# Index scores of four tiles instead of six made one batch further ahead, in a fused attention and feed-forward kernel

**Trace summary.** One profiled execution on the slowest core, in us unless ns is written; L12 is line 12 of the kernel. 1 busy time (PEld: TensorE's weight loads), 2 busy tenths in 40 slices (PEclk: granted clock), 3 DMA queues, 4 the chain that ended last, 5 costly groups with the idle time before them and its releaser, 6 DMA issues. The chain is left out here.

```text
span 780.6 us, 16194 instructions
## 1 busy us (share of the span) xinstructions
PE 622.0 (80%) x6116; PEld 250.3 (32%) x6116; DVE 494.0 (63%) x1188; ACT 494.8 (63%) x748; POOL 312.1 (40%) x392
## 2 busy tenths in 40 slices
PE   4768658753288896888989988888998989859996
PEld 2333223321132222232322323322223223237774
DVE  6438498999428598555779968679996000033441
ACT  2467557531256686677778877878887898814442
POOL 4336536422559683668462677463000000010110
PEclk9889688885578999898999999999999999959999
DMA  4213622242100308122134230321335522021310
GB/s 126 67 42 105 168 79 95 81 125 78 42 2 1 83 2 138 35 73 58 52 72 123 52 82 8 103 58 37 73 82 113 131 70 50 2 79 51 88 55 28
DMA packets 32415, 54.81 MB, mean 70 GB/s; under 512 B 3248, under 2 KB 22608, under 8 KB 29264
## 3 DMA queue, kind: packets, MB, share of 16 engines
q1 hardware_dynamic: 31760, 51.66, 25.3%
q0 software_dynamic: 576, 2.10, 0.9%
HBM read 38.51 MB, written 15.20 MB: 69 GB/s over the span
## 5 line engine op out<-in xcount | busy, mean ns | idle before, releaser
L1148 ACT ACTIVATE probs<-ps_s 128x1024 f32<-128x1024 f32 (+3 forms) x352 | 268.5, 818 | 39.5 <-PE ps_s L1034 38.0
L343 DVE MAX8 best<-index 128x8 f32<-128x256 f32 (+7 forms) x256 | 180.5, 746 | 13.0 <-DVEq L201 13.0
L346 DVE MATCH_REPLACE8 index<-best,index 128x256 f32<-128x256 f32 (+7 forms) x256 | 188.1, 742 | 0.0
L1050 PE MATMUL ps_o<-probs,v_op 128*9 128x512 f32 (+3 forms) x1536 | 163.1, 498 | 7.4 <-ACT out_t L1155 5.4
L1030 PE MATMUL ps_s<-hidden_t,identb 64*64 64x512 bf16 (+3 forms) x1408 | 122.4, 346 | 31.1 <-ACT probs L1148 27.3
L263 PE MATMUL dots_ps<-idx 64*128 64x512 f32 (+3 forms) x384 | 97.6, 588 | 38.9 <-ACT relu L274 31.9
L1034 PE MATMUL ps_s<-q_op,k_op 51*64 51x512 bf16 (+3 forms) x1408 | 118.1, 332 | 0.0
L274 ACT ACTIVATE relu<-dots_ps 128x1024 f32<-128x1024 f32 (+3 forms) x96 | 78.0, 813 | 59.9 <-PE dots_ps L263 49.8
L322 POOL TENSOR_TENSOR index<-index,relu 128x512 f32<-128x512 f32 (+3 forms) x108 | 109.6, 1015 | 9.0
L1265 DVE RECIPROCAL recip<-ps_t 128x16 f32<-128x16 f32 x32 | 8.1, 254 | 137.0 <-PE ps_t L1065 128.5
L1030 PEld LDWEIGHTS ps_s<-hidden_t,identb 64*64 64x64 bf16 x1408 | 41.1, 106 | 149.0 <-ACT probs L1148 87.1
(11 more groups left out here) (93 smaller groups left out, 703.7 us busy)
## 6 DMA issues: line engine op xcount, KB each, us to landing
q_op<-q_parts SPq DMA_DIRECT2D x32, 192.0 KB
k_op<-k_parts SPq DMA_DIRECT2D x32, 192.0 KB
index_rows<-kept SPq DMA_DIRECT2D x6, 768.0 KB, 3.8
q_op<-q_parts SPq DMA_DIRECT2D x32, 128.0 KB
k_op<-k_parts SPq DMA_DIRECT2D x32, 128.0 KB
q_parts<-parts SPq DMA_DIRECT2D x8, 384.0 KB, 2.7
k_parts<-parts SPq DMA_DIRECT2D x8, 384.0 KB, 2.7
idx<-index_rows SPq DMA_DIRECT2D x6, 512.0 KB, 5.8
```

Of the source, the lines that this page charges most:

```text
L343: chain.mark(nc.vector.max(self.best[:, e], scores))
L346: chain.mark(nc.vector.match_replace(scores, self.best[:, e], scores, TAKEN))
L1050: last = nc.tensor.matmul(ps_o[VW * hl:VW * hl + DK + 1, t0 - BANK * g:BANK], v_op[:, b % 2, j, HL * hg + hl, :], probs[:, k % PB, hl, 0:w ...
L1148: nc.scalar.activation(probs[:, k % PB, 2 * p:2 * p + 2, 0:wd], pair_banks[(2 * k + p) % banks][:, :, 0:wd], ACT.Exp, scale=LOGIT_SCALE).t ...
```

**Timings so far.**

| | us |
|---|---|
| median of three runs | 786.29 |
| the profiled execution | 782.42 |
| its span | 780.6 |
| TensorE (PE) busy | 622.0 (80%) |
| VectorE (DVE) busy | 494.0 (63%) |
| ScalarE (ACT) busy | 494.8 (63%) |
| GpSimd (POOL) busy | 312.1 (40%) |
| mean granted TensorE clock | 0.908 |

**Task.**

```python
# x: (4, 1024, 128); 16 heads of 8; 4 index heads of 64; TOP_K = 64
iq = (x @ iq_w.T).reshape(B, S, IDX_HEADS, IDX_DIM)
ik = x @ ik_w.T
iw = x @ iw_w.T
dots = jnp.einsum('bthd,bsd->bths', iq, ik)
index_scores = jnp.sum(jax.nn.relu(dots) * iw[..., None], axis=2)
masked_scores = jnp.where(causal[None], -1000000000.0, index_scores)
_, top_idx = jax.lax.top_k(masked_scores, TOP_K)
bias = jnp.where(top_mask[:, None], 0.0, NEG_INF)      # top_mask: True at top_idx
logits = jnp.einsum('bhtd,bhsd->bhts', Q, K) / jnp.sqrt(jnp.float32(D_K)) + bias
out = jnp.einsum('bhts,bhsd->bhtd', jax.nn.softmax(logits, axis=-1), V)
...
x = x + attn(layernorm(x)); x = x + ffn(layernorm(x))
```

**Modification.** Batch b + 2 gets the scores of its first four tiles (8 chunks) in phase b instead of six (16 chunks), and batch b + 1 those of tiles 4 to 7 (16 chunks) in its own preceding phase instead of tiles 6 and 7 (8 chunks). The chunks of `BEHIND` are laid out over the first 0.54 of a phase's work (before: 0.40), those of `AHEAD` from 0.66 to 0.97 (before: 0.62 to 0.98 in phase 0 and 0.54 to 0.98 in phase 1). In steps: in phases 1 and 2 the `BEHIND` chunks stood behind steps 0 to 17 and now stand behind steps 0 to 24. The first `AHEAD` chunk stood behind step 29 in phase 0 and step 25 in phase 1, and now stands behind step 31 in both. The chunks of batch 1 in phase 0 stay where they are. In phase 1 the sync engine now copies the index operands of batch 3 when it comes to head group 2, as in phase 0, instead of head group 1.

```diff
--- before.py
+++ after.py
@@ -86,8 +86,8 @@
 NEXT_TURNS = {41: 0, 43: 1}
 TURNS = {0: (2, 3), 1: (4, 5)}
 FIRST_AT = {0: range(0, 1), 1: range(1, 3), 2: range(3, EARLY)}
-AHEAD = [c for c, chunk in enumerate(CHUNKS) if chunk[0] < 6]
-BEHIND = [c for c, chunk in enumerate(CHUNKS) if chunk[0] >= 6]
+AHEAD = [c for c, chunk in enumerate(CHUNKS) if chunk[0] < 4]
+BEHIND = [c for c, chunk in enumerate(CHUNKS) if chunk[0] >= 4]
 
 
 def turned_blocks(v):
@@ -154,8 +154,8 @@
     return out
 
 
-BEHIND_AT = laid_out(BEHIND, 0.0, 0.40)
-AHEAD_AT = [laid_out(AHEAD, 0.62, 0.98), laid_out(AHEAD, 0.54, 0.98)]
+BEHIND_AT = laid_out(BEHIND, 0.0, 0.54)
+AHEAD_AT = laid_out(AHEAD, 0.66, 0.97)
 
 
 def chunks_of(b, k):
@@ -166,7 +166,7 @@
     else:
         out = [(b + 1, c) for c in BEHIND_AT[k]]
     if b + 2 < B:
-        out += [(b + 2, c) for c in AHEAD_AT[min(b, 1)][k]]
+        out += [(b + 2, c) for c in AHEAD_AT[k]]
     return out
 
 
@@ -937,7 +937,7 @@
                     if maxima:
                         for g in range(GROUPS):
                             load_maxima(b, hg, g)
-                    if index and hg == (1 if b else 2):
+                    if index and hg == 2:
                         next_index(b + 2)
                     if hg + 2 < HG or more:
```

**Estimate beforehand.** The prediction took PE to bound the kernel where the change acts, with ACT close behind. Its terms summed as 786.3 + 8 - 8 - 5 + 2, about 783 us, with a range of 773 to 795 us.

**Effect.** Run time went down by 1.3%.

The changed kernel took 775.09 us (median of four runs, 770.99 to 778.37) against 786.68 us for the kernel before (median of four, 780.88 to 787.42). The ratio of the runs is 0.9873, with a 95% interval of 0.9833 to 0.9913: the medians lie 11.6 us apart, the ratio gives 10 us, and the interval 7 to 13 us. The prediction was 783 us with a range of 773 to 795, and within 1% as its likeliest case; the measured time lies in the range, near its lower end, and in the case "faster by over 1%", which had a chance of 0.25.

A forecast was written before the change was run, and what follows sets the result against it.

The forecast's parts named there:

- within 1%: Whole kernel: the changed time stays within 1% of the kernel before; chance 0.52.
- faster by over 1%: Whole kernel: the change makes it faster by more than 1%; chance 0.25.
- PE bounds the later phases, and eight chunks are worth about 8 us there: Second and third phases: PE busy 107.7 of 121 and 94.7 of 105 us; the moved chunks priced at about 8 us.
- The first phase is 8 us shorter by the chunks, and the third 8 us longer, and these cancel: First and third phases: eight chunks leave the one and enter the other, some 8 us each way.
- The two later steps hide most of the 7 us wait, about -5 us: First phase: first next-next-batch chunk comes two attention steps later, hiding most of PE's index operand wait, about -5 us.
- The copies, moved later in the second phase, cost +2 us of new wait: Second phase: index copies move from after step 17 to after step 24, seven steps remain; estimated +2 us wait.
- The way to slower: Both later phases: VectorE's selection ends after PE, GpSimd's two-chunk buffer holds PE; 5 us each, 794 us.
- a net of -3 us: Whole kernel: terms +8 - 8 - 5 + 2 on 786.3 us, giving about 783 us.

**Why the prediction was right in direction and too small in size.**

The main cause: in the kernel before, the first attention phase carried two stalls that its other phases did not have, and the change took away the whole of one (GpSimd's backlog at the end of the phase) and part of the other (PE's wait for the index operands, 7.0 us, now 2.5 us). With the index operands copied ahead of the head group's, and nothing else changed, that phase fell from 163.1 to 154.7 us. With GpSimd's additions for the eight moved chunks left out, and nothing else, it fell to 160.0 us. With both it fell to 151.5 us, and the kernel took 774.36 us with all chunks in place. That this is level with the 775.09 us of the changed kernel shows that the stalls are large enough for the gain, but not that the gain is made up alike: the one kernel loses all of the index wait, the other only a part. Moving the chunks of the last batch alone, between two phases without such stalls, gave no gain (ratio 1.0035, interval 0.9995 to 1.0076).

The ledger of the first phase, which became 15.7 us shorter: 0.9 us lie ahead of the first changed instruction and are scatter. Eight chunks at 7.2 us, the mean of what the last batch's chunks gave in the second phase and cost in the third, go to the third phase and come back as a cost of 7.0 us there. The later start of the first chunk gave 2.5 us: put back alone, it made the phase 149.9 us long. GpSimd's backlog at the end gave 2.4 us (3.1 us where the operands had been copied first as well). With 2.4 us the terms make 13.0 us; the other 2.7 us are not isolated by a run. Of them 0.6 us are a shorter wait for the operands (6.33 instead of 6.97 us, with the first chunk at its old step). The traces also show that PE waited 3.6 us less for ScalarE's relu and exponents between the first chunk and step 41, where the kernel before put two chunks behind one step in three places; as the second phase has such places too and paid only 7.3 us for its eight chunks, this does not explain the excess. So of the 8.5 us beyond the chunks 4.9 us are shown by runs, 0.9 us is scatter, and the cause of the rest stays open.

What of the wait for the index operands and its clock is left in the changed kernel, no run took away. An estimate: with both stalls gone the first phase took 151.5 us, less 7.2 us for the chunks 144.3 us, against 147.4 + 0.9 = 148.3 us in the changed kernel, so about 4 us.

- *PE bounds the later phases, and eight chunks are worth about 8 us there.* Right. With only the last batch changed, the second phase gave 7.3 us and the third took 7.0 us. With only the batch before it changed, the second phase took 8.1 us, but there GpSimd's backlog came back at its end (21.7 us behind step 41 instead of 17.4 us), so this figure does not confirm the price.
- *The first phase is 8 us shorter by the chunks, and the third 8 us longer, and these cancel.* This step failed, and it is the one that made the sum too small. Fewer chunks, four tiles ahead instead of six, with the first one still at its old step, shortened the first phase by 13.2 us (1.0 of it scatter ahead of the first changed instruction), not 8. The price had been taken from phases in which neither PE nor the clock suffered from GpSimd's backlog. Some of the excess lies at the end of the first phase. GpSimd ran behind, ScalarE waited 1.98 us for the relu buffer with the exponents queued behind that, PE stood still for 1.88 us, and the granted clock then went to 0.59. With GpSimd relieved, that last part took 17.6 us at full clock instead of 20.0 us at 0.90. It was to be seen beforehand: POOL is busy 4.76, 4.83 and 4.33 of 5 us in the three stretches from 355 to 370 us, at the end of the phase.
- *The two later steps hide most of the 7 us wait, about -5 us.* The wait was hidden as forecast, from 7.0 to 2.5 us, but this term was too large: with the first chunk put back to its old step the wait rose from 2.5 to 6.33 us, but the phase by only 2.5 us. The term counts the wait and leaves out the clock, which stays low for 6.8 us in either case, 1.8 us of it inside the long wait and none of it inside the short one. Only copying the operands first, with no wait at all, kept the clock at 1.00 and gave 8.4 us.
- *The copies, moved later in the second phase, cost +2 us of new wait.* The wait came, at 1.6 us on PE, but PE's other waits in that phase fell from 12.8 to 11.4 us. The phase took 120.0 us, against 120.6 us before, of which the first 2.7 us still lay under the low clock from the end of the first phase; with GpSimd relieved, and so without that low clock, the phase took 119.4 us with all chunks in place. So the cost is nearer to 0.6 than to 2 us.
- *The way to slower: selection and normalising of VectorE come late, with GpSimd's buffer.* It did not come. VectorE ended its selection 1.4 us before PE's first transpose at the end of the third phase, and that phase grew by the chunks' 7 us and no more. (In the trace before the selection ended at 594.29 + 1.22 = 595.5 us, not 595.4, and 5 us more in two phases would make 793 us, not 794.)

The sum predicted a net of -3 us. The phases of the two traces give -15.7 - 0.6 + 7.0 = -9.3 us; the medians give -11.6 us, and the interval allows 7 to 13. That the time still fell into the stated range, 2 us above its lower end, is owed to the width of the range and not to the terms: the costs of the first phase that the sum left out make up most of the difference.

On the order of the copies, the Trainium skill, "DMA: Bandwidth & Descriptors", section "Queues, rings and completion order", states that SP owns one row of the DMA rings, with one ring on each DMA engine, and that each engine consumes descriptors in ring order. The traces agree: behind the head group's twelve copies the index copies of 256 KB landed 15.3 us after their issue (median of two), ahead of them after 5.7 us.

On the clock, the Trainium skill, "TensorE: Matmul & The Clock Gate", section "Part 1: The HAM clock gate", states that the array runs at 1.2 GHz by default and that activity releases 2.4 GHz. The traces agree in that the two falls follow stretches in which PE was busy 1.34 and 2.90 of 5 us, and neither is there where its stall was taken away. How much idleness makes it fall is not shown: with GpSimd relieved PE was busy 2.88 of 5 us from 362 us, and the clock stayed at 1.00; its longest idle piece there was 0.84 us, against 1.88 us.

**What to carry to other kernels.**

Price a piece of work in the stage that it leaves and in the stage that it enters, each from its own rows; if an engine that is free on average (here GpSimd, 40% busy) is nearly always busy where the work lies, the work costs more than its time on the bottleneck engine. A copy that gates the next work belongs ahead of copies with a later deadline in the same queue: one changed condition made the phase 8.4 us shorter and the kernel about 1% faster, most of what the whole rearrangement gave. The rearrangement and this order together were not run. Where totals of one kernel spread by 1 to 2%, compare the lengths of stages between fixed instructions, and use the totals as a check.

**What the runs showed of the hardware.**

- A wait of 2.5 us on PE was followed by as long a fall of the granted clock (6.8 us at 0.50, from 1.3 us behind its end) as came with a wait of 6.33 us (6.8 us at 0.50, from 1.8 us before its end). The length scatters: with waits of 5.7 and 6.4 us it was 10.3 and 10.2 us in two other traces. Shortening a wait gave back less than its difference: 3.8 us less wait gave 2.5 us.
- At the end of the first phase the idle pieces of PE were 1.88 and 0.71 us, each shorter than the waits above, and the clock still went to 0.59, and to 0.50 in the trace with the index operands copied first. In the trace where only the batch before the last was changed the same came at the end of the second phase: 2.12 and 0.69 us idle, then a clock of 0.50.
- Four runs were too few for a difference of half a per cent: the kernel before ranged from 778.8 to 789.8 us in 18 of 19 runs (793.0 us in the other), and phases of equal code differed between traces by up to 2 us.
